# Embedding lookup by one-hot matmuls: order of the first table loads, a third buffer for turned tables, and a later plan for the gathered chunks

**Profile.** One profiled execution on the slowest core, in us unless ns is written; L12 is line 12 of the kernel. 1 busy time (PEld: TensorE's weight loads), 2 busy tenths in 40 slices (PEclk: granted clock), 3 DMA queues, 4 the chain that ended last, 5 costly groups with the idle time before them and its releaser, 6 DMA issues.

```text
span 386.3 us, 6175 instructions
## 1 busy us (share of the span) xinstructions
PE 364.2 (94%) x2166; PEld 313.2 (81%) x2166; DVE 268.7 (70%) x648; ACT 247.5 (64%) x245; POOL 270.8 (70%) x286
## 2 busy tenths in 40 slices
PE   1899769999999999999999999999999999999996
PEld 1688657888688878887888888888888888888896
DVE  8697356576877687768776877687768766875562
ACT  1888427786777577757775767577757775777100
POOL 7777777777777777777777777777777777776000
PEclk9999969999999999999999999999999999999955
DMA  8959999836972796259636943796289633333000
GB/s 204 210 46 258 331 144 277 247 27 127 302 172 25 141 306 153 29 138 326 134 27 171 331 99 27 139 310 154 25 153 320 127 55 25 26 28 27 0 2 1
DMA packets 60330, 54.51 MB, mean 141 GB/s; under 512 B 20236, under 2 KB 54924, under 8 KB 59276
## 3 DMA queue, kind: packets, MB, share of 16 engines
q1 hardware_dynamic: 51148, 45.18, 39.6%
q0 software_dynamic: 8704, 8.93, 22.5%
q10 hardware_dynamic: 448, 0.01, 0.1%
HBM read 53.94 MB, written 0.16 MB: 140 GB/s over the span
## 4 chain that ended last, share of the span: by engine, by line
PE 82%; DVE 7%; SPq 4%; DMA 3%; ACT 2%; issue 1%; ACTq 0%; DVEq 0%
PE looked_ps L772 46%; PE projected_ps L755 23%; PE hidden_ps L795 6%; SPq L275 3%; PE last_ps L795 3%; DVE tableT L574 2%; DMA table_end<-in_L_rec_tables 2%; PE looked_ps L784 1%; DMA digits_dram<-digitsT 1%; PE hidden_ps L830 1%; ACT onehot L400 1%; DVE parts L599 1%; ACT parts L427 1%; DVE picked L610 1%; DVE picked_sum L610 1%
## 5 line engine op out<-in xcount | busy, mean ns | idle before, releaser
L379 POOL DMA_INDIRECT emb<-in_L_rec_tables,row_index x272 | 267.5, 983 | 83.8 <-issue 82.6
L400 ACT ACTIVATE onehot<-key,bias 128x2048 fp32r<-128x2048 f16 (+1 forms) x111 | 216.9, 1957 | 61.7 <-PE looked_ps L772 53.7
L772 PE MATMUL looked_ps<-onehot,parts 128*128 128x512 f32 x864 | 229.4, 408 | 0.0
L772 PEld LDWEIGHTS looked_ps<-onehot,parts 128*128 128x128 f32 x864 | 156.2, 191 | 30.2 <-DVE picked L610 0.9
L755 PEld LDWEIGHTS projected_ps<-w_bd,tableT 128*128 128x128 f32 (+1 forms) x936 | 117.5, 189 | 25.4 <-issue 11.2
L755 PE MATMUL projected_ps<-w_bd,tableT 128*128 128x64 f32 (+1 forms) x936 | 119.3, 272 | 12.3 <-DVE tableT L574 11.8
L574 DVE STREAM_TRANSPOSE tableT<-table 128x512 f32<-128x512 f32 x108 | 76.1, 704 | 7.7 <-DMA table_end<-in_L_rec_tables 7.4
L579 DVE COPY own<-projected_ps 128x128 f32<-128x128 f32 x108 | 30.3, 281 | 54.3 <-PE projected_ps L755 52.8
L427 ACT ACTIVATE parts<-diff 128x128 fp32r<-128x128 f32 x99 | 29.3, 296 | 26.5 <-PE looked_ps L772 14.2
L599 DVE TENSOR_TENSOR parts<-diff,parts 128x128 fp32r<-128x128 f32 x99 | 28.5, 288 | 22.3 <-ACT parts L427 19.1
L584 DVE TENSOR_TENSOR diff<-own 128x128 f32<-128x128 f32 x99 | 28.9, 292 | 3.1
(11 more groups left out here) (99 smaller groups left out, 77.2 us busy)
## 6 DMA issues: line engine op xcount, KB each, us to landing
table<-in_L_rec_tables SPq DMA_DIRECT2D x8, 3072.0 KB
row_bc<-digits_dram SPq DMA_DIRECT2D x8, 1024.0 KB, 5.0
h_bc<-digits_dram SPq DMA_DIRECT2D x9, 512.0 KB, 8.8
emb<-in_L_rec_tables,row_index POOLq DMA_INDIRECT x272, 3.6
e_bc<-digits_dram SPq DMA_DIRECT2D x18, 128.0 KB, 6.4
table<-in_L_rec_tables SPq DMA_DIRECT2D x1, 1536.0 KB
table<-in_L_rec_tables SPq DMA_DIRECT2D x1, 1024.0 KB, 7.9
table<-in_L_rec_tables SPq DMA_DIRECT2D x1, 512.0 KB, 4.4
```

What stands on the lines that cost most here:

```text
L379: pool.indirect_dma_start(out=emb[:, tg % BUFFERS, f, t4 * D:(t4 + 1) * D], out_offset=None, in_=rows_v, in_offset=bass.IndirectOffsetOnAx ...
L400: act.activation(onehot[:, j % SLOTS, cols], key[:, s % 2, cols], ACT.Sigmoid, bias=bias[:, g:g + 1], scale=STEEP).then_inc(made, 1)
L772: last = pe.matmul(looked_ps[q][:, :], parts[:, j % SLOTS, part, :], onehot[:, j % SLOTS, q * BANK:(q + 1) * BANK], start=g == 0 and part ...
```

**Timings so far.**

| | before |
|---|---|
| time, median of 3 runs | 388.85 us (388.5 to 389.95) |
| the profiled execution's own time, and its span | 388.12 us, 386.3 us |
| PE busy | 364.2 us (94%) |
| DVE, ACT, POOL busy | 268.7, 247.5, 270.8 us |
| chain that ended last | PE 82%; DVE 7%; SPq 4%; DMA 3%; ACT 2% |
| mean granted clock of TensorE | 0.969 |
| HBM read | 53.94 MB |

**Task.**

```python
B, F, D, DENSE, CARD = (2048, 26, 64, 13, 12500)
H_BOT, H_TOP = (8, 16)
dense_out = jnp.maximum(dense_x @ w1 + b1, 0.0) @ w2 + b2
emb = jax.vmap(lambda t, idx: t[idx], in_axes=(0, 1), out_axes=1)(tables, sparse_x)
interaction = jnp.concatenate([emb.reshape(emb.shape[0], -1), dense_out], axis=1)
logits = jnp.maximum(interaction @ tw1 + tb1, 0.0) @ tw2 + tb2
return jax.nn.sigmoid(logits)
```

**Modification.** SyncE loads the rest of the first table behind the dense weights, the whole second table right behind that, and only then waits for the stored digits; rows are loaded ahead of ends. The digits are stored from ScalarE's queue, in its step 1. VectorE makes the digits one step earlier and the last columns of the first field at step 11 instead of 6. Turned tables have three buffers instead of two, and VectorE turns a group one step further ahead. The dense part moves from step 10 to step 5. The plan takes chunks from step 24 on instead of 28; 32 chunks fall to steps and 4 are left for the end. `over` shares memory with `whole`, and `weighted` with `wrap`.

```diff
+    TURNED_TABLES = 3
...
-    FIRST_STEP, STEP, ADD, ISSUED, GATHER, LANDS = 12.5, 2.6, 0.9, 4.3, 1.265, 5.0
+    DENSE_STEP = 5
+    FIRST_STEP, STEP, ADD, ISSUED, GATHER, LANDS = 14.5, 2.67, 0.95, 4.3, 1.28, 4.0
...
-        allowed = j % GROUPS in (2, 5, 8, 11) or tg == LAST_TG and (j % GROUPS < WHOLE or j == STEPS - 1)
+        allowed = j > DENSE_STEP + 3 and j % GROUPS in (2, 5, 8, 11) or \
+            tg == LAST_TG and (j % GROUPS < WHOLE or j == STEPS - 1)
...
-        tableT = sb("tableT", [P, 2, GROUP_BLOCKS * RUN * D])
+        tableT = sb("tableT", [P, TURNED_TABLES, GROUP_BLOCKS * RUN * D])
...
-        DENSE_STEP = 10
+        STORE_STEP = 1
...
# sync
             for q in range(QS):
                 looked_weights(sp, q, (1, LOOKED_UP), weights_looked)
-            sp.wait_ge(rest_zeroed, 1)
-            load_table(0, EARLY[1] * GROUP_BLOCKS)
             sp.wait_ge(dense_zeroed, 2)
             sp.dma_start(dense_sb[:, :, 0:DENSE], dense_v).then_inc(dense_loaded, DMA)
...
             sp.dma_start(tb1_row[:, :], tb1.rearrange("(o h) -> o h", o=1)).then_inc(dense_weights, DMA)
-            sp.wait_ge(digits_turned, 1)
-            sp.dma_start(digits_dram.rearrange("s k (p j) -> p (s k) j", p=P),
-                         digitsT[:, :].rearrange("p (k j) -> p k j", j=SUB)).then_inc(digits_stored, DMA)
+            sp.wait_ge(rest_zeroed, 1)
+            load_table(0, EARLY[1] * GROUP_BLOCKS)
+            load_table(1)
             sp.wait_ge(digits_stored, DMA)
             sp.wait_ge(key_ready, BANKS)
+            load_rows(1)
             load_ends(0)
-            load_rows(1)
             load_h(0)
-            load_table(1)
             load_h(1)
...
# scalar
+                if j == STORE_STEP:
+                    act.wait_ge(digits_turned, 1)
+                    act.dma_start(digits_dram.rearrange("s k (p j) -> p (s k) j", p=P),
+                                  digitsT[:, :].rearrange("p (k j) -> p k j", j=SUB)).then_inc(digits_stored, DMA)
...
# vector, turn_table
-                if j >= 2:
-                    dve.wait_ge(projected, j - 1)
+                if j >= TURNED_TABLES:
+                    dve.wait_ge(projected, j - TURNED_TABLES + 1)
...
# vector, the steps
+            turn_table(LEAD + 1)
+            stretch()
             for j in range(STEPS):
                 s, g = divmod(j, GROUPS)
-                if j + LEAD + 1 < STEPS:
-                    turn_table(j + LEAD + 1)
+                if j + LEAD + 2 < STEPS:
+                    turn_table(j + LEAD + 2)
...
                 if j == 0:
-                    stretch()
+                    other_digits()
                 if j == 1:
-                    other_digits()
+                    index_rows(slice(1, TILES), TILES - 1)
                 if j == 2:
-                    index_rows(slice(1, TILES), TILES - 1)
-                if j == 3:
                     other_constants()
...
-                if g == LAST_COLUMNS_STEP:
+                if g == (LAST_COLUMNS_STEP if s else WHOLE - 1):
                     make_last_columns(s)
```

More of the change, by code:

```diff
@@ L147, in embedding_mlp_kernel @@
         wrap = sb("wrap", [P, TILES, GATHERED])
+        weighted = wrap[:, 0:TGS * QS, 0:H_TOP]
         wrapped = sb("wrapped", [P, TILES, GATHERED])
@@ L152, in embedding_mlp_kernel @@
         local = sb("local", [P, LOOKED_UP, TILES], i32)
-        over = sb("over", [P, LOOKED_UP, TILES])
         stretched = sb("stretched", [P, LOOKED_UP, TILES], i32)
@@ L177, in embedding_mlp_kernel @@
         picked_sum = sb("picked_sum", [P, B])
-        weighted = sb("weighted", [P, TGS * QS, H_TOP])
         logits = sb("logits", [P, QS, TGS])
@@ L512, in stretch @@
             def stretch():
-                link(dve.tensor_scalar(over[:, :, :], local[:, :, :], float(WHOLE * GROUP_ROWS), 0.0, ALU.subtract, ALU.max))
+                link(dve.tensor_scalar(whole[:, :, :], local[:, :, :], float(WHOLE * GROUP_ROWS), 0.0, ALU.subtract, ALU.max))
                 dve.tensor_scalar(beyond[:, :, :], local[:, :, :], float(WHOLE * GROUP_ROWS), None, ALU.is_ge)
-                link(dve.scalar_tensor_tensor(stretched[:, :, :], over[:, :, :], float(P // SUB - 1), local[:, :, :],
+                link(dve.scalar_tensor_tensor(stretched[:, :, :], whole[:, :, :], float(P // SUB - 1), local[:, :, :],
                                               ALU.mult, ALU.add))
@@ L565, in turn_table @@
                     dve.wait_ge(table_loaded[s % 2], fill(TABLE_LOADS * (s // 2 + 1)))
-                if j >= 2:
-                    dve.wait_ge(projected, j - 1)
+                if j >= TURNED_TABLES:
+                    dve.wait_ge(projected, j - TURNED_TABLES + 1)
                 if g == WHOLE:
-                    turned, rows = tableT[:, j % 2, 0:GROUP_BLOCKS * D], table_end[:, s % 2, :]
+                    turned, rows = tableT[:, j % TURNED_TABLES, 0:GROUP_BLOCKS * D], table_end[:, s % 2, :]
                 else:
                     first = g * GROUP_BLOCKS
-                    turned = tableT[:, j % 2, :].rearrange("p (d k i) -> p d k i", d=DBLKS, i=SUB)
+                    turned = tableT[:, j % TURNED_TABLES, :].rearrange("p (d k i) -> p d k i", d=DBLKS, i=SUB)
                     rows = table[:, s % 2, first:first + GROUP_BLOCKS, :].rearrange("p q (r d i) -> p d (q r) i", r=RUN, d=DBLKS)
@@ L749, in project @@
                 if g == WHOLE:
-                    turned = tableT[:, j % 2, 0:GROUP_BLOCKS * D].rearrange("p (b d n) -> p d b n", d=DBLKS, b=GROUP_BLOCKS)
+                    turned = tableT[:, j % TURNED_TABLES, 0:GROUP_BLOCKS * D].rearrange("p (b d n) -> p d b n", d=DBLKS, b=GROUP_BLOCKS)
                 else:
-                    turned = tableT[:, j % 2, :].rearrange("p (d b n) -> p d b n", d=DBLKS, b=GROUP_BLOCKS)
+                    turned = tableT[:, j % TURNED_TABLES, :].rearrange("p (d b n) -> p d b n", d=DBLKS, b=GROUP_BLOCKS)
                 for b in range(GROUP_BLOCKS):
```

**After the run.** Faster: a run takes 4.5% less time than it did.

The changed kernel takes 370.94 us (median of 4 runs, 369.53 to 372.52) against 388.68 us (median of 4) before. The ratio is 0.9545, 95% interval 0.9495 to 0.9594: 17.7 us, or 4.6%, faster.

What follows compares the result with a forecast made beforehand. The prediction took TensorE, busy for 94% of the span, to bound the kernel. It subtracted 8.6 us (hole and low clock), 2.8 us (field boundaries) and 2.3 us (tail) from 388.85 us: 375.2 us, between 372.0 and 380.5.

Steps and rivals of the forecast that it cites:

- The hole at the second field: At the turn to the second field: issuing its table some 15 us earlier removes TensorE's idle time and slow clock, 8.6 us.
- The low clock: After TensorE's 5.4 us idle at the second field: granted clock 0.50 slows lookups and projections, estimated at 3.2 us.
- The field boundaries: At eight field boundaries: TensorE's waits for turned tables share 3.6 us; turning one step further ahead removes 2.8 us.
- The tail: At the end: three chunks, 24 matmuls, move into the steps, 5.3 us less and 3.0 us more, 2.3 us gained.
- The risk that was named: Second field's key rows, behind 4.5 MB of tables, may make VectorE wait some microseconds at steps 2 or 7.

**Why the time fell by 17.7 us and not by 13.7 us.**

**The main cause.** TensorE sets the end, and the change removed nearly all its idle time behind the start, by two things of about equal weight.

One is the third buffer for turned tables. With it taken out again the changed kernel took 380.5 us instead of 370.9 us: 9.6 us. VectorE turns a group one step sooner, ahead of the picks at a field boundary, and TensorE no longer waits there.

The other is the order at the start, and it takes both the early load of the second table and the early dense part (the matmuls for the 13 dense features). With the second table's load put back behind the loads of the digits the changed kernel took 373.8 us, with the dense part put back to step 10 it took 374.5 us, with both put back 379.4 us: 2.8, 3.6 and 8.5 us. That the two together cost 2 us more than the sum of the single losses is not clear of the scatter, and the traces do not show it: at the start of step 25 the three kernels were 2.0, 4.2 and 6.7 us behind the changed one. The late table leaves VectorE waiting 6.9 us, and the dense part ahead of that wait, which holds TensorE for 3.8 us, lets it work through most of it: 0.64 us idle, where it was 5.8 us with the dense part behind the wait. The early table pushes the rows for the second field's keys back, VectorE waits 4 to 6 us for those, and again the dense work fills it.

The plan of the chunks is the small third part: with the old one it took 372.7 us, 1.7 us more, and 2.3 us more by the traces. The three parts sum to 19.8 us and the whole is 17.7 us. With two buffers the waits of the start reach TensorE too (1.9 us by step 9), so a part of the start is counted in both; the scatter can make up the rest.

One thing is left open. With the table's load and the dense part both put back the kernel was still 9.1 us faster than before, while the third buffer alone gave 4.4 us and the plan 1.7 us. No run assigns the other 3 us. The change also loads the rest of the first table behind the dense weights, stores the digits from ScalarE's queue, makes them a step earlier and makes the first field's last columns later, and none of these was put back alone.

**The hole at the second field, forecast at 8.6 us: size about right, cause only half, and so in part by luck.** The forecast took the 5.4 us of idle time and 3.2 us of low clock and laid their end to the early load of the table. By the end of the second field the changed kernel is 7.7 us ahead. But the early load by itself did not do that: put back, it cost 2.8 us. With two buffers for turned tables the changed kernel was only 4.5 us ahead at that point, so 3.2 us of the 7.7 us are the third buffer's. That the dense part moved ahead of the wait was in the diff and had no term in the sum. Nor did the 0.8 us by which the changed kernel is behind at step 1: VectorE now turns one group more and stretches the indices ahead of the first step. Both together cost this; the third buffer alone in the kernel before, and the changed kernel with two buffers, were not behind there (19.23 and 19.48 us, against 19.46 us before and 20.26 us in the changed kernel).

The low clock was priced rightly. Before, and with both moves undone, the granted clock was 0.50 after 5.4 and 5.8 us without a matmul, and eight lookups took 3.8 and 3.0 us instead of 2.1 us. From the end of the hole to step 13 TensorE took 9.5 us before; the same work adds up to some 6.6 us by the rows of the changed kernel, so I estimate 2.9 us for the low clock. The Trainium skill, "TensorE: Matmul & The Clock Gate", Part 1, says that a hardware block sets the rate "based on how busy the PE has been recently"; by that rule the traces agree.

**The field boundaries, forecast at 2.8 us: this is the step that failed.** The fields behind the start gave 7.1 us. The forecast added the idle times of the waits (3.6 us for eight) and took some four fifths of them. (It also named the longest wait for a turned table, 8.2 us, as the hole; that wait is the start of the kernel and stands in both traces. Its sum did not use it.) But an idle time of 0.42 us goes with 0.72 us from lookup to lookup (3.44 against 2.72 us). The seven boundaries behind step 25, with 3.35 us of idle time, gave 5.7 us. The idle time is counted from the modelled end of the last matmul, and that end lies behind the point at which the next matmul would have started: at this boundary the matmul that waited started 0.82 us after the one before it, and without a wait that distance is 0.23 us, so 0.59 us are lost there; the rest goes in the first matmuls behind the wait. The Trainium skill, "Perfetto Trace Analysis", Tensor Engine Instruction (MATMUL, LD_WEIGHTS), says that the profiler "estimates" the end time; the trace agrees, since successive lookups start 0.23 us apart and each is shown as 0.39 us long.

Some 1.4 us of the 7.1 us come from no wait at all: a plain step takes 2.72 us instead of 2.74 us. With two buffers in use and the tensors in place the steps were 2.74 us again, so it may hang on when VectorE and ScalarE run against TensorE. That is not shown: which access meets which was not tried.

**The tail, forecast at 2.3 us: right.** The traces give 2.6 us and the run with the old plan 1.7 us. Chunk matmuls cost 0.22 us each at the low clock of the end and about half of that in the steps.

**The risk that was named: it came, and TensorE did not stop for it.** VectorE did wait 4.0 us for the rows of the second field's keys. The third buffer and the dense work bridged it: with two buffers TensorE was idle for 2.3 us there, with the dense part late for 2.65 us.

**What to carry to other kernels.**

Price a wait of TensorE by the distance between the starts of the same instructions, with the wait and without, not by the idle column: here 0.42 us of idle time was 0.72 us of time, at one field boundary after the other. When a load comes late, independent work of the waiting engine moved ahead of the wait can be worth as much as moving the load (here 3.6 and 2.8 us); a diff that does both needs a term for each. And a further step of lookahead brings the consumer to a missing input sooner: put into the kernel before alone, the third buffer made the hole 8.3 us instead of 5.4 us, and was still worth 4.4 us.

**What the runs showed of the hardware.**

With the dense part alone put back, a gap of 2.65 us in TensorE's work was followed by a granted clock of 0.57 in the next 4 us, most of them at the lower of its two levels, while gaps of 2.34 us (two buffers) and 0.64 us (second table late) were followed by full speed. And in the kernel before with the third buffer alone, where the clock was back at 1.00 from 62 to 70 us and TensorE was busy all that time, it fell once more, and eight lookups took 3.42 us instead of 2.1 us. Each of these is one traced execution.

The small piece of a table that SyncE issues right behind the 3 MB piece took 10.7 us to issue in the changed kernel, and everything else of SyncE's queue stood behind it. The digits' store, 144 KB, is slow beside such a load, even from another queue. The changed kernel's timeline, and what its rows' issue waited for:

```profile
23.28 0.40 ACTq L445 DMA_DIRECT2D digits_dram<-digitsT  x1
36.82 0.34 SPq L285 DMA_DIRECT2D row_bc<-digits_dram  x1
...
SPq L285 <- DMA digits_dram<-digitsT: 6.7, 1, 6.7
```

The rows wait for nothing but the stored digits (the table's last piece had been issued at 30.0 us), so the store took up to 13.5 us from its issue. Before the change, with no table in the way, it landed 4.0 us after its issue, and with the second table alone late the rows were issued at 27.6 us (the store at 22.2 us). That is where VectorE's wait for the rows comes from. That the store shares the DMA engines with the table is argued from these times; no run took the store apart.
